# Turning only 64 of 128 query rows in the last key block of an attention tile

**Profiler page.** The page is one execution under the profiler, slowest core; times in us unless marked ns, Lnnn a source line. Parts: engine busy times, 40 slices in busy tenths (PEclk is TensorE's granted clock), DMA queues, the critical chain, the costliest instruction groups (busy, mean ns, idle before and its releaser), DMA issues.

```text
span 202.9 us, 3649 instructions; the slowest of 8 cores (201.3 to 202.9 us)
## 1 busy us (share of the span) xinstructions
PE 190.3 (94%) x1189; PEld 169.3 (83%) x1189; DVE 135.1 (67%) x328; ACT 135.0 (67%) x296; POOL 133.7 (66%) x88
## 2 busy tenths in 40 slices
PE   7189999999999999999999999996999999999993
PEld 2057678889989989799999999884999999999992
DVE  2569889779765777865787679847397352434544
ACT  2552669798987989788789878554775566464230
POOL 0047627799979999996987983422399976885000
PEclk9859999999999999999999999999999999999999
DMA  5999960298603003207700020000016666020001
GB/s 150 225 274 321 322 250 8 70 273 318 223 0 103 3 0 117 91 0 188 229 2 3 0 79 3 0 0 3 0 44 210 230 219 204 34 78 0 3 0 52
DMA packets 6498, 21.96 MB, mean 108 GB/s; under 512 B 848, under 2 KB 1360, under 8 KB 6480
## 3 DMA queue, kind: packets, MB, share of 16 engines
q1 hardware_dynamic: 6480, 21.73, 34.6%
HBM read 21.46 MB, written 0.26 MB: 107 GB/s over the span
## 4 chain that ended last, share of the span: by engine, by line
PE 71%; POOL 10%; DVE 5%; DMA 4%; ACT 4%; issue 3%; SPq 1%; DVEq 0%; ACTq 0%; POOLq 0%
PE PS L429 18%; PE PS L431 17%; PE PS L430 17%; PE PS L512 7%; DMA id_f<-ident 4%; PE PS L498 4%; POOL rot_lo L1194 4%; PE PS L645 3%; PE PS L436 2%; POOL rot_f L1221 2%; POOL gu_lo L1194 2%; PE PS L525 2%; POOL qk_lo L1194 1%; POOL v_lo L1194 1%; ACT rot_hi L683 1%
## 5 line engine op out<-in xcount | busy, mean ns | idle before, releaser
L1194 POOL TENSOR_TENSOR gu_lo<-raw_gu,gu_hi 128x768 fp32r<-128x768 f32 x16 | 29.3, 1846 | 7.6 <-ACT gu_hi L683 4.6
L1194 POOL TENSOR_TENSOR rot_lo<-rot_f,rot_hi 128x768 fp32r<-128x768 f32 x14 | 25.8, 1843 | 9.4 <-ACT rot_hi L683 9.3
L1221 POOL TENSOR_TENSOR rot_f<-cosx,sinx 128x768 f32<-128x768 f32 x14 | 28.1, 2008 | 3.7 <-DVE sinx L984 3.7
L1161 DVE SCALAR_TENSOR_TENSOR hv<-PS,w_tok,sil 128x96 f32<-128x96 f32 x64 | 15.7, 311 | 21.4 <-PE PS L431 19.5
L980 DVE TENSOR_TENSOR cosx<-PS,rope_sb 128x768 f32<-128x768 f32 x16 | 15.3, 957 | 16.9 <-PE PS L431 16.9
L753 ACT ACTIVATE prob<-PS,negmax 128x256 f32<-128x256 f32 (+1 forms) x31 | 17.6, 574 | 11.7 <-DVE negmax L991 11.7
L1194 POOL TENSOR_TENSOR qk_lo<-raw_qk,qk_hi 128x512 fp32r<-128x512 f32 x16 | 21.5, 1347 | 3.1 <-ACT qk_hi L683 3.0
L429 PE MATMUL PS<-h_hi,qk_hi 128*128 128x512 f32 (+1 forms) x64 | 22.0, 344 | 0.7 <-DVE sinx L984 0.4
L429 PE MATMUL PS<-gu_hi,h_hi 128*128 128x384 f32 x64 | 22.0, 344 | 0.4 <-DVE h_lo L1110 0.4
L431 PE MATMUL PS<-gu_hi,h_lo 128*128 128x384 f32 x64 | 21.7, 338 | 0.0
L430 PE MATMUL PS<-gu_lo,h_hi 128*128 128x384 f32 x64 | 21.6, 338 | 0.0
(11 more groups left out here) (133 smaller groups left out, 560.5 us busy)
## 6 DMA issues: line engine op xcount, KB each, us to landing
raw_gu<-wgu SPq DMA_DIRECT2D x8, 768.0 KB, 5.8
raw_qk<-wqk SPq DMA_DIRECT2D x8, 512.0 KB, 5.4
raw_d<-wd SPq DMA_DIRECT2D x8, 384.0 KB, 4.1
raw_v<-wv SPq DMA_DIRECT2D x4, 512.0 KB, 10.8
raw_o<-wo SPq DMA_DIRECT2D x4, 512.0 KB, 11.4
wcols_sb<-wcols SPq DMA_DIRECT2D x2, 512.0 KB, 10.7
rope_sb<-rope SPq DMA_DIRECT2D x1, 768.0 KB, 13.7
xn<-x SPq DMA_DIRECT2D x2, 256.0 KB, 3.9
```

Source lines behind the costliest of these rows:

```text
L1161: last = nc.vector.scalar_tensor_tensor(hv[:, s % HV, cols], up[:, cols], w_tok[:, t, g * GE + e:g * GE + e + 1], sil[:, s % SIL, cols], A ...
L1194: return nc.gpsimd.tensor_tensor(dst, src, hi.bitcast(F32), ALU.subtract)
L1221: nc.gpsimd.tensor_tensor(rot_f[:, :], cosx[:, :], sinx[:, :], ALU.add).then_inc(rotated, 1)
```

**Timings so far.**

- time, median of 3: 204.59 us (203.98 to 205.07)
- the profiled execution: 204.68 us
- its span on the slowest core: 202.9 us (cores: 201.3 to 202.9)
- TensorE matmul busy: 190.3 us, 94% of the span
- TensorE weight load busy (overlaps the matmuls): 169.3 us, 83%
- VectorE, ScalarE, GpSimd busy: 135.1, 135.0, 133.7 us
- share of the chain that ended last: PE, POOL, DVE, DMA, ACT: 71%, 10%, 5%, 4%, 4%
- of it, transposes of the probabilities (L498): 4%
- of it, value products L512 and L525: 7% and 2%

**Computes.**

```python
q = rope(einsum('bim,mhd->bhid', x, wq)); k = rope(einsum('bim,mhd->bhid', x, wk))
v = einsum('bim,mhd->bhid', x, wv)               # B, T, M = 4, 512, 256; H, D = 16, 128
s = einsum('bhid,bhjd->bhij', q * mult, k * mult)
s = s - INFTY_APPROX * (i < j)                   # a query sees no later key
p = softmax(s, axis=-1)
r = einsum('bhid,hdm->bim', einsum('bhij,bhjd->bhid', p, v), wo)
```

**Modification.** In the last key block of a tile, the transpose reads only probability rows 64 to 127, with the matching 64x64 corner of the identity, and writes 64 columns of PSUM instead of 128. The value products of the last two heads use only these 64 columns for that block. The other 64 columns of the PSUM block are no longer written by a transpose; ScalarE's copy still takes them along, and no product reads them. Two of the warm-up matmuls at the start now write the two banks of the transposes, one each, instead of the bank `BK_Y`; their total stays 12.

```diff
+        def seen_from(t, k):
+
+            return P - OWN if k == KEYS[t] // P - 1 else 0
...
-                    for k in range(KEYS[t] // P):
-                        last = nc.tensor.transpose(PS[:, BK_T[t], k * P:(k + 1) * P],
-                                                   prob_of(m, t)[:, k * P:(k + 1) * P], id_f[:, :])
+                    blocks = KEYS[t] // P
+                    for k in range(blocks):
+                        last = nc.tensor.transpose(PS[:, BK_T[t], k * P + seen_from(t, k):(k + 1) * P],
+                                                   prob_of(m, t)[seen_from(t, k):P, k * P:(k + 1) * P],
+                                                   id_f[seen_from(t, k):P, seen_from(t, k):P])
                     last.then_inc(turned, 1)
...
                 for k in range(blocks):
-                    last = nc.tensor.matmul(last_out[m, t], vals[:, g % 2, k, j * D:(j + 1) * D],
-                                            turned_of(m, t)[:, k, :], start=(k == 0), stop=(k == blocks - 1))
+                    seen = seen_from(t, k)
+                    last = nc.tensor.matmul(last_out[m, t][:, seen:P], vals[:, g % 2, k, j * D:(j + 1) * D],
+                                            turned_of(m, t)[:, k, seen:P], start=(k == 0), stop=(k == blocks - 1))
                 last.then_inc(pv_done, 1)
...
             pe.wait_ge(idle_set, 1)
-            keep_warm(WARM_FIRST, BK_Y)
+            for bank in BK_T:
+                keep_warm(1, bank)
+            keep_warm(WARM_FIRST - 2, BK_Y)
             pe.wait_ge(ld_id, 16)
             turn_h(0)
             keep_warm(WARM_TURN[0], BK_Y)
```

**After the run.** The changed kernel takes 211.03 us (median; 210.52 us the fastest), the kernel before 205.22 us beside it: ratio 1.03, 95% interval 1.0267 to 1.0333. It is 3% slower, and not 0.5% faster. Medians are of all executions and ratios of the undisturbed ones alone, so the two can differ by a few tenths of a per cent.

A forecast was written before the change was run, and what follows sets the result against it. The prediction took GpSimd's products to bound attention until about 85 us and TensorE after; 0.48 + 0.16 + 0.38 us saved, together 1.0 us, gave 203.6 us, with 202.8 to 207.8 us as the range.

The forecast's parts named there:

- the sum of the gain: After about 85 us on TensorE: 0.48 us from six heads' transposes, 0.16 us behind them, 0.38 us from value products; together 1.0 us.
- a 64-row transpose at 0.07 us: In the transpose groups: a shortened transpose costs about 0.07 us against 0.11 us for a full one, giving 0.04 us each.
- The rival: At 128/64-row borders after 85 us: lost overlap costs 0.16 us each, 32 borders, 5.1 us, giving 208.7 us; three chances in ten.
- the early heads: Before about 85 us: GpSimd's products hold the chain, so shorter transposes there only lengthen TensorE's idle time and count nothing.
- The narrower value products: In the last two heads: four last value products of two passes each give 8 x 0.047 = 0.38 us.
- The warm-up matmuls: At the kernel's start: the moved matmuls lie ahead of the first transposes and cost nothing.

**Why the forecast of a gain was wrong.**

**The main cause.** Each time TensorE goes from 128-row work to 64-row work or back it loses about 0.16 us: the next weight load doesn't start under the running matmul, as it does between full transposes, 0.11 us ahead, but only together with its own matmul. The change brings four such borders into each of 14 heads, and two into each of the four groups of the last two heads, 64 in all. A head became 0.54 us longer (from 6.52 to 7.06 us), and the kernel 5.8 us slower (205.22 to 211.03). The same instructions ordered so that a head has two borders took 206.85 us, against 204.34 us for the kernel before on that chip. With all six transposes of a head on 64 rows, and so two borders and three times as many short transposes, it took 205.19 us. With the narrow block turned over all 128 rows, without a border, it took 206.08 us; with the same products on 64 rows, 215.95 us. The Trainium skill, TensorEngine Tiling (Array Packing), section Key Properties, says that a change of tiling mode, unlike a change of tile, drains TensorE. By that rule each border costs and neighbours of one form don't; the traces agree, with 0.20 to 0.26 us from start to start at the borders of the changed kernel and 0.06 us between 64-row transposes from the second of a run on.

**The step that failed: the sum of the gain had no term for the border.** The forecast of 1.0 us of gain priced a 64-row transpose at 0.07 us from a 64-wide product that stands among other 128-row products. That size holds inside a run of 64-row transposes, whose starts lie 0.06 us apart from the second on. But no instruction of the kernel before used fewer than 128 rows, so no row there could price the way in and out; the sum took the price of a run of equals for an instruction that stands alone between unlike ones. Per head 2 x 0.046 = 0.09 us gained stand against about 0.63 us for four borders.

**The rival named the right mechanism, and its price was near.** The forecast's own strongest objection said that the overlap of neighbours could be lost, 0.16 us per border, from a transpose recorded at 0.27 us whose successor starts 0.11 us later. The runs measured 0.15 to 0.17 us. That the numbers meet is in part luck: if the overlap were lost just so, a start would come 0.27 us after a transpose, and the starts at borders lie 0.15 to 0.26 us apart, with the rest of the loss in the starts behind them. It was given three chances in ten, and came out at 208.7 us, 2.3 us under what was measured.

**A second step that failed, and why the rival's sum was low: the early heads weren't hidden.** The forecast, and its rival too, took everything before 85 us as held by GpSimd, since the chain ran through GpSimd there; the rival so counted 32 of the 64 borders. But TensorE had next to no slack there either. This is what TensorE waited for from 34 to 150 us in the kernel before, the view of waits (us in total, times, longest):

```profile
PE PS L429 <- DVE ao_lo L1005: 0.8, 1, 0.8
PE PS L429 <- DVE h_lo L1110: 0.4, 1, 0.4
PE PS L622 <- ACT h_f L788: 0.3, 1, 0.3
PE PS L525 <- ACT sinx L683: 0.2, 1, 0.2
PE PS L525 <- issue: 0.2, 1, 0.2
PE PS L429 <- POOL qk_lo L1194: 0.2, 1, 0.2
```

Only 0.2 us of it is on GpSimd. The groups of transposes of five early heads begin at 54.54, 61.74, 68.95, 76.16 and 83.35 us before, 7.20 us apart, and at 55.28, 63.02, 70.77, 78.52 and 86.26 us after, 7.74 us apart: the four heads between them pay the full 0.54 us too. A chain names the one that came last; two engines can be nearly level. Three early heads did absorb something: the first two intervals grew by 0.04 and 0.34 us, and the head behind the group of 83.35 us became 0.26 us shorter. Together that is 1.5 us of the 14 x 0.54 = 7.6 us, a fifth. In the head behind the group of 83.35 us TensorE really waited for GpSimd; the kernel before and the kernel after, the start of the group and of the scores behind it:

```profile
83.35 0.82 PE L498 MATMUL PS<-id_f,prob 128*128 128x128 f32 x6
84.30 0.50 PE L429 MATMUL PS<-rot_hi 128*128 128x512 f32 x1
```

```profile
86.26 1.16 PE L503 MATMUL PS<-id_f,prob 128*128 128x128 f32 x6
87.34 0.50 PE L433 MATMUL PS<-rot_hi 128*128 128x512 f32 x1
```

Before, the scores began 0.95 us after the group where 0.58 us was usual (97.90 to 98.48): 0.37 us of waiting, which a full busy share conceals because ends of matmuls are modelled. GpSimd's product for these scores (`rot_lo`) ends at 84.24 us, just ahead of them. Likewise the projections behind them start 0.40 us after the last score product (85.33 to 85.73), where 0.12 us is usual (77.74 to 77.86), just behind the end of GpSimd's `qk_lo` at 85.67 us. After, the scores start 1.08 us after the group, as in other heads, and GpSimd's `rot_lo` has ended before the group starts. From the first group (34.12 and 33.93 us) to that of the last head but one (130.27 and 136.24) the growth is 102.31 - 96.15 = 6.16 us. That is nearly all of it, the profiled executions being 204.68 and 210.9 us; the last two heads, up to the last projection (139.14 and 145.36), grew by 0.25 us more.

**The narrower value products gave less than forecast.** They were put at 0.38 us for eight passes. The twelve passes that took 1.40 us before take 141.66 - 140.30 = 1.36 us after, with four of them narrow, so 0.01 us per pass where 0.047 was taken. Between the two narrow passes of a block only 0.06 us pass (140.62 to 140.68), but the two starts behind them come after 0.11 and 0.17 us (140.79 and 140.96), where 0.11 us is usual: what the narrow pass gives, the next full one takes back. That the full-width weight load, which stays as it was, sets this pace was not tested apart.

**The warm-up matmuls** that moved to other banks cost nothing that can be seen: the first group of transposes starts at 33.93 us and not at 34.12.

**What to carry to other kernels.**

A 64-row matmul between 128-row ones costs two borders, here about 0.16 us each, while cutting a 128x128 transpose to 64 rows and 64 columns gives only 0.046 us. So cut rows only where a long run of instructions shares the cut: by these figures two borders are paid for by about seven such transposes (0.32 / 0.046, an estimate), and six in a row still took 0.06 us more than six full ones. Grouping the cut ones side by side lessens the loss (from 5.8 to 2.5 us here) but doesn't turn it into a gain. Columns can be cut without a border, yet a pair of narrow value passes between full ones gave only about 0.01 us per pass. A price read between equal neighbours doesn't hold for an instruction that stands between unlike ones, and a form that the trace doesn't contain needs a term of its own in the sum. Before work is called hidden behind another engine, look at how long the bound engine really waits there, and not only at whose name is on the chain.

**What the runs showed of the hardware.**

Between 64-row transposes the starts lie 0.062 us apart from the second of a run on, and 0.11 us between the first and the second, against 0.108 us for full ones, so the narrowing itself works. A change between 128 and 64 rows costs 0.15 to 0.17 us over the stretch, for transposes and, by the same reckoning, for plain f32 products; the weight load starts only with its matmul at both, on the way in and on the way out. The recorded durations tell little of this (0.27 us for a full transpose and for a lone short one, 0.22 us for a short one behind another, 0.33 us for a full one behind a short one); the loss shows only in the distances between starts and in the idle time of the weight load.
